# Row sums of the softmax by transposes and a sum on VectorE, in place of one-column products

## The chip, the cores and the metric

One NeuronCore of a Trainium2 chip runs the whole program. The metric is the device time of one execution in microseconds (us), the median over several runs. The engines are TensorE (matrix products into PSUM, the profile's PE, with its weight loads as PEld), VectorE (DVE), ScalarE (ACT), GpSimd (POOL) and SyncE (SP, which here issues all transfers). They run side by side, each in program order, and wait for each other by semaphores.

## The reference

`x` holds 2048 tokens of 128 numbers. The reference does three residual steps: half a grouped expert layer, an attention layer, and half the expert layer again, each on a layer norm of `x`. The change lies in the attention layer, which has 16 heads of size 64:

```
q = x @ wq.T;  latent = x @ w_kv_down.T;  k, v = latent @ w_k_up.T, latent @ w_v_up.T
q, k = rope(q), rope(k)
scores = q @ k.T / sqrt(64) + causal            # per head, 2048 x 2048
probs  = softmax(scores)                        # exp(s - max) / row sum
out    = (probs @ v) @ wo.T
```

The row sum is the denominator of the softmax: for each head and query the sum of the exponentials over all keys.

## The kernel before

The attention works on pairs of heads, eight of them one after the other; a hardware loop runs over pairs 1 to 6, the first and the last are written out. Within a pair there are four units, b = 0 to 3, one for each block of 512 queries. A unit has 4b + 4 steps, one for each block of 128 keys up to the diagonal, so a pair has 40 steps. In a step TensorE makes the transposed scores of both heads (keys on the partitions, queries along the free axis; L852, L854, and L858 for the causal mask), ScalarE takes the exponential into `probs` (L1116), GpSimd adds `probs` of both heads into `rowacc` (L556), and on every second step TensorE multiplies two steps' `probs` with the latent values into bank 6 (L835).

So `rowacc[:, b % 2, h, :]` holds, after a unit, 128 partial sums per query, one on each partition. They are added over the partitions by the task "rowsum": eight products, one for each head h and tile tt of 128 queries, with 128 columns of `rowacc` as the stationary operand and a column of ones as the moving one (L818). That puts the sums of 128 queries onto the partitions, one column each in bank 7. VectorE takes the reciprocal into `rinv` (L1355). The task "outproj" of the same query block multiplies `o_sb` with the output weights (L805), and VectorE adds it into `x_sb`, scaled by `rinv` (L1368).

Beside the steps stand tasks, and an order written out by hand, PLAN, says at which step of which unit each is done, ahead of the probs products of the step or behind them. Every engine walks the same list. The tasks:

- "proj blk kind": rotary queries (kind 0) or keys (kind 1) of a block are projected by three products (L769); ScalarE turns the halves (L1090).
- "split blk kind": VectorE finishes the rotary embedding of that projection by five operations (L1325, L1327, L1330, L1334, L1336); the last one frees the bank. SP then moves the parts by sixteen transfers a block (L446), first those of the queries, then those of the keys. The transfers of a block for the next pair also wait until the scores of unit 3 have got past that block's keys.
- "max blk tt c": scores of 128 queries against 512 keys for both heads (L779, with L782 on the diagonal), of which VectorE takes the row maximum (L1343).
- "colmax" and "shift": the maxima are put together (L1350), transposed into bank 7 (L791), and written by ScalarE into `q_sides` as what the scores are shifted by (L1098).
- "rowsum" and "outproj", as above, for the unit before.
- "weights": VectorE makes the low parts of the next pair's weights (L1246).

Tasks "proj", "max" and "outproj" write PSUM through two pairs of banks, 2 and 3, 4 and 5, in turn; here these are called the alternating banks. `own_duo` makes TensorE wait, before such a task, until VectorE has read what the last use of that pair of banks left there (the task two places before); `duo_free` counts that, and `duo_full` tells the readers that a task is done. `Count` numbers the uses. Around the row sums the order is this (a bar parts what stands ahead of the probs products from what stands behind; VectorE's own tasks in brackets):

- Unit 0, step 2: max 2 0 1, max 2 0 2 | rowsum. Step 3: max 2 2 0, outproj | max 2 1 0.
- Unit 1, step 0: proj 3 0 | (split 3 0). Step 1: rowsum | max 2 1 1. Step 2: | proj 3 1, (split 3 1).
- Unit 2, step 1: max 3 0 2 | (weights 0), max 3 0 1. Step 2: max 3 0 3 | rowsum. Step 3: max 3 1 3, outproj | max 3 2 1.
- Unit 3, step 1: (split 0 0) | proj 1 0, (split 0 1). Step 2: rowsum | (split 1 0). Step 3: outproj | proj 1 1. Step 6: max 0 0 0 | max 0 3 0, max 0 1 0.

The proj, split and max tasks of unit 3 prepare the next pair, so the last pair has none of them; nor has it "weights". The row sum of the last unit of all is done behind the loop, among the first products of the second expert layer.

Of the kernel before, what the change touches and what calls it, by code (L numbers as in the profile page):

```python
# [25 lines left out]
AX_X = mybir.AxisListType.X  # L26

P = 128
# [70 lines left out]
def for_next(task, b):  # L99
    return task[0] in PREPARING and (b == 3 or b == 2 and task[0] in ("weights", "proj"))  # L100
# [17 lines left out]
def done_in(p):  # L118

    if p < 0:  # L120
        return tasks_ahead()
    if p == PAIRS:
        return [(TAIL, ("rowsum",)), (TAIL, ("outproj",))]
    return [(at, t) for b in range(NC) for at, t in in_order(b) if done_here(t, b, p == 0, p == PAIRS - 1)]


# [18 lines left out]
        return p * each + (first - each)  # L145


DUO = Count(lambda t: t[0] in ("max", "proj", "outproj"))
ROPES = Count(lambda t: t[0] == "proj")
SPLITS = Count(lambda t: t[0] == "split")  # L150
SHIFTS = Count(lambda t: t[0] == "shift")
ROWSUMS = Count(lambda t: t[0] == "rowsum")
DUO_LAST = DUO.at[PAIRS, TAIL, "outproj"]
DUO_FIRST = DUO_LAST % 2

# [23 lines left out]
def proj_of(blk, kind, pair):  # L179

    at = next(at for b in range(NC) for at, t in in_order(b) if t == ("proj", blk, kind))
    return at, pair - 1 if for_next(("proj",), at[0]) else pair


def outproj_of(blk):
# [67 lines left out]
def macaron_kernel(nc, x_in, wq, w_kv_down, w_k_up, w_v_up, wo, controller, f1, bias, f2,  # L253
                   rope_cos, rope_sin, tie, out):
    persistent, ffn_memory, attn_memory = ExitStack(), ExitStack(), ExitStack()
    with persistent:
# [59 lines left out]
        with attn_memory:  # L316
            def ab(name, shape, dtype=F32):
                return sb(name, shape, dtype, attn_memory)

            xT_hi = ab("xT_hi", [P, S], F32R)  # L320
            xT_lo = ab("xT_lo", [P, S], F32R)
            cos_sb = ab("cos_sb", [P, S])
            sin_sb = ab("sin_sb", [P, S])
            rope_a = ab("rope_a", [P, 2, 512])
            unused = ab("unused", [P, 4, 512])
            parts = ab("parts", [P, 2, 2, 2, 512], F32R)
            hi, lo = parts[:, :, :, 0, :], parts[:, :, :, 1, :]
            q_sides = ab("q_sides", [P, 2, 2, S], F32R)
            q_split = q_sides[:, 0, :, :]
            q_shift = q_sides[:, 1, :, :]  # L330
            k_sides = ab("k_sides", [P, 2, 2, S], F32R)
            k_twice = k_sides[:, 0, :, :]
            k_ones = k_sides[:, 1, :, :]
            latent = ab("latent", [P, NT, LAT])
            probs = ab("probs", [P, 4, 2, 512])
            rowacc = ab("rowacc", [P, 2, 2, 512])
            rinv = ab("rinv", [P, 8])
            o_sb = ab("o_sb", [P, 2, 512])
            row_max = ab("row_max", [P, 2, TPC, 2, NC])
# [133 lines left out]
        def _(pool):  # L473
# [61 lines left out]
            def pair_steps(p, last_pair):  # L535
                for b in range(NC):
                    for i in range(UNIT_STEPS[b]):
                        if b > 0 and i == 0:
                            continue
                        n = STEPS * p + UNIT_START[b] + i  # L540
                        q0 = 128 * max(i - 4 * b, 0)
                        slot = probs[:, (UNIT_START[b] + i) % 4, :, :]
                        pool.wait_ge(exp_done, 2 * (n + 1))
                        acc = rowacc[:, b % 2, :, q0:512]
                        if i == 0:

                            wait(pool, rowsum_mm, 4 * p - 1)
                            before = zero_col[:, :].unsqueeze(2).broadcast_to([P, 2, 512])
                        elif b > 0 and i == 1:

                            wait(pool, rowsum_mm, 4 * p + b - 1)
                            before = probs[:, UNIT_START[b] % 4, :, :]
                        else:
                            pool.wait_ge(acc_done, accs_until(p, b, i - 1))
                            before = acc
                        nc.gpsimd.tensor_tensor(acc, slot[:, :, q0:512], before, ALU.add).then_inc(acc_done, 1)  # L556
                        if last_pair and b == NC - 1 and i in (7, 9):
                            low_parts_xn(1, (i - 7) // 2)
# [11 lines left out]
        def _(pe):  # L570
# [186 lines left out]
            def task(at, t, p):  # L757
# [27 lines left out]
                elif t[0] == "shift":  # L785

                    pe.wait_ge(max_ready, 4 * pair + t[1] + 1)
                    wait(pe, shift_ready, 2 * SHIFTS(at, p))
                    wait(pe, rinv_ready, ROWSUMS(at, p))
                    for tt in range(TPC):  # L790
                        last = nc.tensor.transpose(psum[0:SHIFT_ROWS, 7, P * tt:P * tt + P], max_col[:, tt, :],  # L791
                                                   ident[:, :])
                    last.then_inc(shift_mm, 1)
                elif t[0] == "rowsum":

                    row_sums(accs_until(p, b, -1), b + 1, 2 * SHIFTS(at, p), ROWSUMS(at, p))
# [12 lines left out]

            def row_sums(accs, b, shifts_read, sums_read):  # L810

                pe.wait_ge(acc_done, accs)

                wait(pe, shift_ready, shifts_read)
                wait(pe, rinv_ready, sums_read)
                for h in range(2):
                    for tt in range(TPC):
                        last = nc.tensor.matmul(psum[:, 7, TPC * h + tt:TPC * h + tt + 1],  # L818
                                                rowacc[:, b % 2, h, P * tt:P * tt + P], ones_col[:, :],
                                                start=True, stop=True)  # L820
                last.then_inc(rowsum_mm, 1)

# [102 lines left out]
            pv(PAIRS, 0, -1)  # L925

            dispatch(1, range(0, 2))
            row_sums(ACCS * PAIRS, 1, 2 * SHIFTS.total, ROWSUMS.total - 1)
            dispatch(1, range(2, 4))

            pe.wait_ge(logit_sum, NC + 3)
# [239 lines left out]
        def _(dve):  # L1171
# [136 lines left out]
            def task(at, t, p):  # L1308
# [42 lines left out]
                                         row_max[:, :, :, t[1] % 2, 0:t[1] + 1], AX_X).then_inc(max_ready, 1)  # L1351
                elif t[0] == "rowsum":
                    before = 4 * p + b - 1
                    dve.wait_ge(rowsum_mm, before + 1)
                    nc.vector.reciprocal(rinv[:, :], psum[:, 7, 0:8]).then_inc(rinv_ready, 1)  # L1355
                    dve.wait_ge(rinv_ready, before + 1)
                elif t[0] == "outproj":

                    before = 4 * p + b - 1
# [51 lines left out]
            task(TAIL, ("rowsum",), PAIRS)  # L1411
            copy_dispatched(1, (3,))
            task(TAIL, ("outproj",), PAIRS)
            copy_dispatched(1, (5,))
# [44 lines left out]
```

## Time and profile before

| | |
|---|---|
| timed runs | 1212.59, 1213.8, 1217.93 us; median 1213.8 us |
| profiled execution | 1222.77 us, of which the span of the profiled instructions is 1220.8 us |
| granted TensorE clock, mean over the span | 0.942 |
| TensorE (PE) busy | 1086.3 us, 89% of the span |
| TensorE weight loads (PEld) busy | 668.1 us, 55% |
| VectorE busy | 777.6 us, 64% |
| ScalarE busy | 538.6 us, 44% |
| GpSimd busy | 639.9 us, 52% |

Busy times of the engines lie beside each other. A granted clock of 1.00 is TensorE's upper level, 2.4 GHz, and 0.50 the lower, 1.2 GHz. Times in timelines count from the start of the span. The pair that is read most closely runs from 541 to 667 us.

### The profile page before, as it was taken

How to read it: one execution, taken by the hardware profiler on the slowest of the kernel's cores; microseconds unless marked ns; L12 is line 12 of the kernel's file. 1: busy time of each engine (PE TensorE's matmuls, PEld its weight loads, DVE VectorE, ACT ScalarE, POOL GpSimd, SP SyncE). 2: the span in 40 equal slices, each digit the busy share in tenths (PEclk: the TensorE clock that was granted, in tenths of full speed). 3: DMA queues.
4: the chain of work that ended last, by engine and by line, in shares of the span. 5: the costliest groups of instructions: out<-in, count | busy, mean ns of one | idle time of the engine just before them, and what ended most of it. 6: DMA issues, size and time to landing. Idle time of an engine off the chain costs nothing.

```text
span 1220.8 us, 18986 instructions
## 1 busy us (share of the span) xinstructions
PE 1086.3 (89%) x6334; PEld 668.1 (55%) x6334; DVE 777.6 (64%) x1251; ACT 538.6 (44%) x1026; POOL 639.9 (52%) x339
## 2 busy tenths in 40 slices
PE   4786699899989999899989998999899989998857
PEld 3575455556555655466536654665466555555436
DVE  8568576556755676567555756476647664774575
ACT  3643244443354435343444454344434444335644
POOL 3312146564566456645664566455754666465720
PEclk9795599998998999999999999999989999998999
DMA  7023320242024101411041204220422033200211
GB/s 228 2 70 75 81 52 1 56 100 52 1 53 99 39 18 31 110 30 35 12 111 32 52 0 103 51 52 0 100 55 52 0 80 75 52 1 1 94 46 35
DMA packets 44522, 65.21 MB, mean 53 GB/s; under 512 B 11104, under 2 KB 16448, under 8 KB 44224
## 3 DMA queue, kind: packets, MB, share of 16 engines
q1 hardware_dynamic: 44480, 64.65, 21.9%
q8 instruction: 26, 0.43, 0.1%
q14 instruction: 16, 0.13, 0.0%
HBM read 13.24 MB, written 1.05 MB: 12 GB/s over the span
## 4 chain that ended last, share of the span: by engine, by line
PE 68%; DVE 12%; SPq 8%; ACT 5%; issue 4%; DMA 3%; POOL 1%; ACTq 0%; DVEq 0%; POOLq 0%
PE psum L835 17%; PE psum L779 11%; PE psum L852 10%; PE psum L854 8%; SPq L446 8%; PE psum L818 5%; DVE row_max L1343 4%; PE psum L769 3%; PE psum L805 3%; PE psum L708 2%; DMA k_sides<-parts 2%; PE psum L858 1%; PE psum L782 1%; ACT probs L1116 1%; PE psum L791 1%
## 5 line engine op out<-in xcount | busy, mean ns | idle before, releaser
L556 POOL TENSOR_TENSOR rowacc<-probs,rowacc 128x1024 f32<-128x1024 f32 (+3 forms) x264 | 521.4, 1975 | 253.8 <-ACT probs L1116 245.1
L1116 ACT ACTIVATE probs<-psum 128x512 f32<-128x512 f32 (+3 forms) x640 | 314.8, 530 | 484.4 <-PE psum L854 309.6
L1343 DVE TENSOR_REDUCE row_max<-psum 128x2 f32<-128x1024 f32 (+3 forms) x320 | 330.5, 1062 | 200.8 <-PE psum L782 103.0
L835 PE MATMUL psum<-probs,latent 128*64 128x512 f32 (+3 forms) x1280 | 278.8, 557 | 0.0
L852 PE MATMUL psum<-q_sides,k_sides 128*128 128x512 f32 (+3 forms) x640 | 264.9, 414 | 14.1 <-ACT probs L1116 12.9
L779 PE MATMUL psum<-k_sides,q_sides 128*128 128x512 f32 (+3 forms) x640 | 221.5, 428 | 54.6 <-DMA k_sides<-parts 33.0
L854 PE MATMUL psum<-q_sides,k_sides 128*128 128x512 f32 (+3 forms) x640 | 237.2, 371 | 0.0
L779 PEld LDWEIGHTS psum<-k_sides,q_sides 128*128 128x128 f32 x640 | 115.9, 201 | 124.7 <-issue 71.4
L852 PEld LDWEIGHTS psum<-q_sides,k_sides 128*128 128x128 f32 x640 | 124.1, 194 | 106.2 <-issue 46.4
L835 PEld LDWEIGHTS psum<-probs,latent 128*64 128x64 f32 x1280 | 79.9, 140 | 124.5 <-issue 99.9
L854 PEld LDWEIGHTS psum<-q_sides,k_sides 128*128 128x128 f32 x640 | 123.4, 193 | 13.5 <-issue 0.7
L556 POOL TENSOR_TENSOR rowacc<-probs 128x1024 f32<-128x1024 f32 x24 | 57.2, 2384 | 130.9 <-ACT probs L1116 130.9
L1325 DVE TENSOR_TENSOR rope_a<-psum,cos_sb 128x512 f32<-128x512 f32 x64 | 45.2, 706 | 89.9 <-ACT psum L1090 88.9
L1090 ACT COPY psum<-psum 64x512 f32<-64x512 f32 x128 | 71.4, 558 | 52.5 <-PE psum L769 49.8
L1368 DVE SCALAR_TENSOR_TENSOR x_sb<-psum,rinv,x_sb 128x128 f32<-128x128 f32 x256 | 71.9, 344 | 10.9 <-PE psum L805 9.8
L818 PEld LDWEIGHTS psum<-ones_col,rowacc 128*128 128x128 f32 x512 | 61.8, 194 | 3.8 <-ACT q_sides L1098 2.1
L818 PE MATMUL psum<-ones_col,rowacc 128*128 128x1 f32 x512 | 60.8, 248 | 1.5 <-ACT q_sides L1098 1.3
L782 PE MATMUL psum<-causal_bf,ident_bf 128*128 128x128 bf16 x256 | 60.2, 240 | 0.0
L858 PE MATMUL psum<-causalT_bf,ident_bf 128*128 128x128 bf16 x256 | 59.8, 234 | 0.0
L1330 DVE TENSOR_TENSOR psum<-psum,rope_a 128x512 f32<-128x512 f32 x64 | 44.8, 700 | 7.0 <-DVE psum L1327 0.5
L556 POOL TENSOR_TENSOR rowacc<-probs,zero_col 128x1024 f32<-128x1024 f32 x8 | 15.1, 1892 | 60.9 <-ACT probs L1116 60.9
L1334 DVE CAST parts<-psum 128x512 fp32r<-128x512 f32 x64 | 44.3, 692 | 3.4
(110 smaller groups left out, 1001.6 us busy)
## 6 DMA issues: line engine op xcount, KB each, us to landing
q_sides<-parts SPq DMA_DIRECT2D x128, 128.0 KB, 2.4
k_sides<-parts SPq DMA_DIRECT2D x128, 128.0 KB, 2.4
q_sides<-parts SPq DMA_DIRECT2D x128, 64.0 KB, 2.0
k_sides<-parts SPq DMA_DIRECT2D x128, 64.0 KB, 2.0
f_sb<-in_L_ffn_f_dram SPq DMA_DIRECT2D x2, 2048.0 KB, 8.9
x_sb<-in_L_attn_x_dram SPq DMA_DIRECT2D x4, 256.0 KB, 3.7
cos_sb<-in_rope_cos_dram SPq DMA_DIRECT2D x4, 256.0 KB, 3.1
sin_sb<-in_rope_sin_dram SPq DMA_DIRECT2D x16, 64.0 KB, 2.8
```

The costliest lines, as they stand in the source:

```text
L446: sp.dma_start(at_.bitcast(F32), of_.bitcast(F32)).then_inc(qk_ready[blk], 16)
L556: nc.gpsimd.tensor_tensor(acc, slot[:, :, q0:512], before, ALU.add).then_inc(acc_done, 1)
L779: last = nc.tensor.matmul(psum[:, bank + 1 - h, 0:n], q_split[:, h, q0:q0 + P], k_twice[:, h, 512 * c:512 * c + n], start=True, stop=c < blk)
L782: last = nc.tensor.matmul(psum[:, bank + 1 - h, n - P:n], ident_bf[:, :], causal_bf[:, :], start=False, stop=True)
L818: last = nc.tensor.matmul(psum[:, 7, TPC * h + tt:TPC * h + tt + 1], rowacc[:, b % 2, h, P * tt:P * tt + P], ones_col[:, :], start=True, s ...
L835: last = nc.tensor.matmul(psum[64 * h:64 * h + 64, 6, q0:512], latent[:, i, :], probs[:, (UNIT_START[b] + i) % 4, h, q0:512], start=i == 0 ...
L852: nc.tensor.matmul(psum[:, h, q0:512], k_twice[:, h, keys], q_split[:, h, cols], start=True, stop=False)
L854: done = nc.tensor.matmul(psum[:, h, q0:512], k_ones[:, h, keys], q_shift[:, h, cols], start=False, stop=i < 4 * b)
L858: done = nc.tensor.matmul(psum[:, h, q0:q0 + P], ident_bf[:, :], causalT_bf[:, :], start=False, stop=True)
L1116: nc.scalar.activation(probs[:, (UNIT_START[b] + i) % 4, h, q0:512], psum[:, h, q0:512], ACT.Exp, scale=DH ** -0.5).then_inc(exp_done, 1)
L1343: nc.vector.reduce_max(row_max[:, :, tt, blk % 2, c:c + 1], psum[:, 2 + 2 * turn:4 + 2 * turn, 0:n], AX_X).then_inc(duo_free[turn], 1)
L1368: added = nc.vector.scalar_tensor_tensor(out=tok, in0=psum[:, 2 + 2 * turn + h, P * tt:P * tt + P], scalar=rinv[:, TPC * h + tt:TPC * h + ...
```

## The change

The task "rowsum" no longer multiplies with a column of ones into bank 7. It transposes the eight 128x128 blocks of `rowacc` into an alternating pair of banks (head h into the h-th bank of the pair), and VectorE sums each block along the free axis there into the new `sums`, and takes the reciprocal from `sums`. With that "rowsum" is a user of the alternating banks, between its neighbours in the same list. The waits for bank 7 (the row sum for the shift's reading, the shift for the reciprocal) go; GpSimd's waits go over to the new semaphore. The row sum behind the loop stays as it was, under the name "last_rowsum".

```diff
-DUO = Count(lambda t: t[0] in ("max", "proj", "outproj"))
+DUO = Count(lambda t: t[0] in ("max", "proj", "rowsum", "outproj"))
...
+            sums = ab("sums", [P, 8])
...
-                            wait(pool, rowsum_mm, 4 * p + b - 1)
+                            if not (isinstance(p, int) and p == 0 and b == 1):
+                                pool.wait_ge(duo_full, duo_use(rowsum_in(b - 1), p) + 1)
...
-                    wait(pe, rinv_ready, ROWSUMS(at, p))
...
-                    row_sums(accs_until(p, b, -1), b + 1, 2 * SHIFTS(at, p), ROWSUMS(at, p))
+                    pe.wait_ge(acc_done, accs_until(p, b, -1))
+                    bank = own_duo(at, p)
+                    for h in range(2):
+                        for tt in range(TPC):
+                            last = nc.tensor.transpose(psum[:, bank + h, P * tt:P * tt + P],
+                                                       rowacc[:, (b + 1) % 2, h, P * tt:P * tt + P], ident[:, :])
+                    last.then_inc(duo_full, 1)
...
-                    dve.wait_ge(rowsum_mm, before + 1)
-                    nc.vector.reciprocal(rinv[:, :], psum[:, 7, 0:8]).then_inc(rinv_ready, 1)
-                    dve.wait_ge(rinv_ready, before + 1)
+                    turn = duo_turn(at, p)
+                    dve.wait_ge(duo_full, duo_use(at, p) + 1)
+                    nc.vector.reduce_sum(sums[:, :], psum[:, 2 + 2 * turn:4 + 2 * turn, :].rearrange(
+                        "q h (t k) -> q (h t) k", k=P), AX_X).then_inc(duo_free[turn], 1)
+                    dve.wait_ge(duo_free[turn], same_duo_before(at, p) + 1)
+                    if not (isinstance(p, int) and p == 0 and b == 1):
+                        last, in_pair = (outproj_of(b - 2), p) if b > 0 else (outproj_of(2), p - 1)
+                        dve.wait_ge(duo_free[duo_turn(last, in_pair)], same_duo_before(last, in_pair) + 1)
+                    nc.vector.reciprocal(rinv[:, :], sums[:, :]).then_inc(rinv_ready, 1)
+                    dve.wait_ge(rinv_ready, before + 1)
```

## Rows read from the trace of the kernel before

**Rows 1.** The page: busy time of each engine, and the chain by engine and line.

```profile
PE 1086.3 (89%) x6334; PEld 668.1 (55%) x6334; DVE 777.6 (64%) x1251; ACT 538.6 (44%) x1026; POOL 639.9 (52%) x339
...
PE 68%; DVE 12%; SPq 8%; ACT 5%; issue 4%; DMA 3%; POOL 1%; ACTq 0%; DVEq 0%; POOLq 0%
PE psum L835 17%; PE psum L779 11%; PE psum L852 10%; PE psum L854 8%; SPq L446 8%; PE psum L818 5%; DVE row_max L1343 4%; PE psum L769 3%; PE psum L805 3%; PE psum L708 2%; DMA k_sides<-parts 2%; PE psum L858 1%; PE psum L782 1%; ACT probs L1116 1%; PE psum L791 1%
```

**Rows 2.** Waits of TensorE, 541 to 667 us: total us, times, longest.

```profile
PE psum L779 <- DMA k_sides<-parts: 4.6, 2, 2.5
```

**Rows 3.** Timeline of TensorE, unit 1: start us, us, engine, line, operation, tiles, count.

```profile
540.67 1.84 PE L818 MATMUL psum<-ones_col,rowacc 128*128 128x1 f32 x16
542.44 0.87 PE L835 MATMUL psum<-probs,latent 128*64 128x256 f32 x8
543.24 0.73 PE L779 MATMUL psum<-k_sides,q_sides 128*128 128x512 f32 x2
```

**Rows 4.** Timeline of TensorE: fp32 transposes of the second expert layer.

```profile
1205.11 3.68 PE L733 MATMUL psum<-ident,interT 128*128 128x128 f32 x32 [1.20 <-DVE interT L1269]
```

**Rows 5.** Groups by line and form, whole span: count, busy us, mean ns.

```profile
L1343 DVE TENSOR_REDUCE row_max<-psum 128x2 f32<-128x1024 f32 x224 | 268.4, 1222 | 113.2 <-PE psum L779 96.2 <-PE psum L782 15.4
...
L1202 DVE TENSOR_REDUCE best<-logits 128x16 f32<-128x512 f32 x8 | 5.5, 686 | 0.3
```

**Rows 6.** Timeline of unit 0, TensorE and VectorE, 526.5 to 535.7 us.

```profile
529.75 1.56 DVE L1343 TENSOR_REDUCE row_max<-psum 128x2 f32<-128x1024 f32 x2 [2.09 <-PE psum L779]
...
530.24 1.95 PE L818 MATMUL psum<-ones_col,rowacc 128*128 128x1 f32 x16 [0.21 <-ACT q_sides L1098]
...
532.04 0.30 PE L852 MATMUL psum<-q_sides,k_sides 128*128 128x128 f32 x1
```

**Rows 7.** Timeline of VectorE, unit 1: last operation of split 3 0.

```profile
544.09 0.69 DVE L1336 TENSOR_TENSOR parts<-psum,parts 128x512 fp32r<-128x512 f32 x1
```

**Rows 8.** Timelines of unit 2: TensorE (row sum) and VectorE (maxima).

```profile
568.16 1.90 PE L818 MATMUL psum<-ones_col,rowacc 128*128 128x1 f32 x16
...
568.55 1.54 DVE L1343 TENSOR_REDUCE row_max<-psum 128x2 f32<-128x1024 f32 x2
```

**Rows 9.** Timeline of VectorE, unit 3: reciprocal, first and last operation of split 1 0.

```profile
606.03 0.21 DVE L1355 RECIPROCAL rinv<-psum 128x8 f32<-128x8 f32 x1 [4.34 <-PE psum L818]
606.37 0.69 DVE L1325 TENSOR_TENSOR rope_a<-psum,cos_sb 128x512 f32<-128x512 f32 x1
...
609.23 0.69 DVE L1336 TENSOR_TENSOR parts<-psum,parts 128x512 fp32r<-128x512 f32 x1
```

**Rows 10.** Timeline of TensorE, unit 3: row sum, outproj, first max of next pair.

```profile
604.15 1.84 PE L818 MATMUL psum<-ones_col,rowacc 128*128 128x1 f32 x16
...
606.97 1.16 PE L805 MATMUL psum<-w_out,o_sb 64*128 64x128 f32 x16
...
618.94 0.33 PE L779 MATMUL psum<-k_sides,q_sides 128*128 128x128 f32 x1 [2.04 <-DMA k_sides<-parts]
```

**Rows 11.** Timeline of SP, 524 to 660 us: transfers of next pair's first block.

```profile
607.07 5.17 SPq L446 DMA_DIRECT2D q_sides<-parts  x8
```

**Rows 12.** Busy time by stretch (PE, PEld, DVE, ACT, POOL), granted clock, DMA; then TensorE's timeline.

```profile
1206.00:1213.00 7.00, 7.00 (x109) 6.27 (x108) 4.74 (x7) 3.29 (x6) 0.00 (x0) 1.00 0.01 2
635.20:638.60 3.40, 3.40 (x10) 0.76 (x8) 0.73 (x1) 1.15 (x2) 2.02 (x1) 0.50 0.32 73
532.80:536.20 3.40, 3.40 (x21) 2.26 (x22) 1.66 (x3) 0.33 (x2) 0.72 (x1) 0.50 0.00 0
618.90:622.30 3.40, 3.36 (x19) 2.43 (x19) 2.25 (x3) 0.94 (x2) 1.63 (x1) 1.00 0.00 0
...
633.93 0.73 PE L779 MATMUL psum<-k_sides,q_sides 128*128 128x512 f32 x2 [2.54 <-DMA k_sides<-parts]
635.72 3.35 PE L835 MATMUL psum<-probs,latent 128*64 128x512 f32 x8
642.84 1.94 PE L835 MATMUL psum<-probs,latent 128*64 128x512 f32 x8
```

More of the change, by code:

```diff
@@ L122, in done_in @@
     if p == PAIRS:
-        return [(TAIL, ("rowsum",)), (TAIL, ("outproj",))]
+        return [(TAIL, ("last_rowsum",)), (TAIL, ("outproj",))]
     return [(at, t) for b in range(NC) for at, t in in_order(b) if done_here(t, b, p == 0, p == PAIRS - 1)]
@@ L151 @@
 SHIFTS = Count(lambda t: t[0] == "shift")
-ROWSUMS = Count(lambda t: t[0] == "rowsum")
 DUO_LAST = DUO.at[PAIRS, TAIL, "outproj"]
@@ L182, in proj_of, with rowsum_in @@
     return at, pair - 1 if for_next(("proj",), at[0]) else pair
+def rowsum_in(b):
+    return next(at for at, t in in_order(b) if t[0] == "rowsum")
 def outproj_of(blk):
@@ L545, in pair_steps @@
                         if i == 0:
-                            wait(pool, rowsum_mm, 4 * p - 1)
+                            if not (isinstance(p, int) and p == 0):
+                                pool.wait_ge(duo_full, duo_use(rowsum_in(3), p - 1) + 1)
                             before = zero_col[:, :].unsqueeze(2).broadcast_to([P, 2, 512])
                         elif b > 0 and i == 1:
-                            wait(pool, rowsum_mm, 4 * p + b - 1)
+                            if not (isinstance(p, int) and p == 0 and b == 1):
+                                pool.wait_ge(duo_full, duo_use(rowsum_in(b - 1), p) + 1)
                             before = probs[:, UNIT_START[b] % 4, :, :]
@@ L808, in task, with last_row_sums @@
                     last.then_inc(duo_full, 1)
[L810 to L815, printed above, removed]
+            def last_row_sums():
+                pe.wait_ge(acc_done, ACCS * PAIRS)
+                pe.wait_ge(shift_ready, 2 * SHIFTS.total)
                 for h in range(2):
@@ L818, in row_sums @@
                         last = nc.tensor.matmul(psum[:, 7, TPC * h + tt:TPC * h + tt + 1],
-                                                rowacc[:, b % 2, h, P * tt:P * tt + P], ones_col[:, :],
+                                                rowacc[:, 1, h, P * tt:P * tt + P], ones_col[:, :],
                                                 start=True, stop=True)
@@ L927, in _ @@
             dispatch(1, range(0, 2))
-            row_sums(ACCS * PAIRS, 1, 2 * SHIFTS.total, ROWSUMS.total - 1)
+            last_row_sums()
             dispatch(1, range(2, 4))
@@ L1353, in task @@
                     before = 4 * p + b - 1
-                    dve.wait_ge(rowsum_mm, before + 1)
+                    turn = duo_turn(at, p)
[8 more added lines that the diff above has]
+                    dve.wait_ge(rinv_ready, before + 1)
+                elif t[0] == "last_rowsum":
+                    dve.wait_ge(rowsum_mm, 1)
                     nc.vector.reciprocal(rinv[:, :], psum[:, 7, 0:8]).then_inc(rinv_ready, 1)
-                    dve.wait_ge(rinv_ready, before + 1)
+                    dve.wait_ge(rinv_ready, 4 * PAIRS)
                 elif t[0] == "outproj":
@@ L1410, in _ @@
             copy_dispatched(1, (1,))
-            task(TAIL, ("rowsum",), PAIRS)
+            task(TAIL, ("last_rowsum",), PAIRS)
             copy_dispatched(1, (3,))
```

## The prediction

> **What bounds the kernel now.** I read the page first: engine shares, then the chain of waits. TensorE is busy for 89% of the span and carries 68% of the chain; VectorE is busy for 64% [rows 1]. The line of the one-column products (L818) has 5% of the chain, so the row sums do lie on the path. Next come TensorE's waits over one head pair, 541 to 667 us: some 8 us in all, of which 4.6 us are two waits for the transfers of the next pair's keys [rows 2]. So between those two places TensorE runs without a pause, and whatever makes it late there stays. Then I read the timeline of TensorE and VectorE around each of the four row sums of a pair. The pairs repeat every 126 us almost to the hundredth of a microsecond, so one pair stands for all.
>
> **TensorE's own cost.** A row sum is sixteen passes (eight fp32 products, two each); the next instruction starts 1.77 us after the first [rows 3]. The replacement is eight fp32 transposes of 128 columns, one pass each; 32 of that kind took 3.68 us [rows 4], so eight take 0.92 us. That is 0.8 us less, and 31 of the 32 row sums are changed: at most 25 us gained.
>
> **VectorE's own cost.** The reciprocal stays. In front of it comes a sum over 1024 PSUM elements with eight results. The nearest row, a maximum over 1024 with two results, takes 1.22 us; 512 elements with sixteen results take 0.69 us, so the number of results adds nothing visible [rows 5]. I take 1.22 us, 38 us in all. VectorE has that much idle time; the question is only who waits for it.
>
> **The banks.** A task in the alternating banks waits until the task two places before it has been read by VectorE. Inserting the row sum R does three things: R waits for the task before the last one; the task after R now waits for the task just before R, which earlier had one task more of time; the next one waits for R's own sum. All other distances stay. So each row sum has its own bill. Two waits fall away, R's for ScalarE's read of bank 7 (0.21 us in unit 0 [rows 6]) and the shift's for the reciprocal; GpSimd's wait for the row sum is met a whole unit before it is asked, as before, and nothing new is issued on SP.
>
> Unit 0: R now waits for "max 2 0 1". VectorE starts the two maxima at 529.75 and ends the first at 530.98 [rows 6]. R starts at 531.05 in place of 530.24 and ends at 531.97, where 532.04 was. -0.1 us, seven times: -0.7. (Without the bank wait it would be -0.8 each; with a maximum that comes 0.5 us later, +0.4.) The output projection behind it needs R's sum, which ends at 533.4, before TensorE gets there.
>
> Unit 1: the order is proj 3 0, R, max 2 1 1. Before, max 2 1 1 waited for nothing. Now it needs the bank of proj 3 0, which is free when the split of proj 3 0 ends: 544.09 + 0.69 = 544.78 [rows 7]. TensorE would get there at 542.4 (543.24 less the 0.8 saved [rows 3]) and stands for 2.5 us. Max 2 1 1 starts at 544.9: +1.7 us, eight times: +13.6. Queued behind it on TensorE are the scores of step 2 and proj 3 1, and behind that ScalarE's copies and the next split, all later by the same 1.7. VectorE does R's sum directly behind the split, until 546.0; proj 3 1 needs that bank only at 546.6, so it adds nothing.
>
> Unit 2: R needs the bank of max 3 0 1, whose reduction starts at 568.55 and ends at 569.78, because low weights sit ahead of it on VectorE. R started at 568.16 [rows 8]; now at 569.85, and ends at 570.8 where 568.16 + 1.77 = 569.9 was: +0.9 us, seven times +6.3. In the last pair there are no such weights: -0.6.
>
> Unit 3: the order is proj 1 0, R, outproj, proj 1 1. The outproj now needs the split of proj 1 0. On VectorE this split stands behind the row sum: the reciprocal ran at 606.03, the split from 606.37 to 609.92 [rows 9]. With R's transposes done at 605.25, the sum until 606.5 and the reciprocal behind it, the split runs from 606.95 to 610.5. TensorE has finished the scores of step 3 at 606.2 and waits until 610.6 for an outproj that started at 606.97 [rows 10]: +3.6 us. Not all of it is kept. The transfers of the next pair's first block are released by those scores (SP started at 607.07 [rows 11]) and come 0.8 us earlier; TensorE stood idle for 2.04 us before max 0 0 0 at 618.94 to wait for them [rows 10], and that idle time pays back 2.0. Max 0 0 0 starts at 620.5: +1.6 us. The next block's transfers hang on the scores right behind it, so they move along. Seven times +11.2; the last pair has no proj in this unit, so it keeps -0.8. If the split were not late the unit would give -0.8; if nothing were paid back, +3.6.
>
> Sum: -0.7 + 13.6 + 6.3 - 0.6 + 11.2 - 0.8 = +29.0 us.
>
> **The clock.** After a 2.54 us wait (633.93 [rows 12]) the granted clock of the next 3.4 us was 0.50, that is 1.2 GHz, and eight products of L835 took 3.35 us in place of 1.94: 1.4 us lost. After the 2.04 us wait at 618.94 it stayed at 1.00. The new wait in unit 3 is 4.4 us, so I charge 1.4 us in seven pairs, 9.8. The one in unit 1 (2.5 us) is like the one that lost the clock; I charge five of eight, 7.0. In unit 0 the clock fell behind the one-column products (532.80 [rows 12]); the shorter transposes may spare this in two of seven, -2.8. Together +14, with bounds of 0 (no fall) and +34 (a fall behind all 24 row sums of units 1 to 3).
>
> Do transposes hold the clock up? From 1206 to 1213 us TensorE did nothing but fp32 transposes and small products, 109 passes in all, at a granted 1.00, which is 2.4 GHz [rows 12]; so I let them count as work. The Trainium skill ("TensorE: Matmul & The Clock Gate", Part 4, PE-mode transpose) speaks against this: it says that transposes don't count as busy in the same way and that the full clock doesn't come on in them. By that rule every row sum would be an idle stretch; the trace, as far as it goes, disagrees.
>
> **The sum.** +29 + 14 = +43 us. The profiled execution took 1222.8 us (span 1220.8 and 2.0 around it) and would become 1266; it was 9 us above the median of the timed runs, 1213.8. I put the same difference on the median: 1257 us.
>
> **Rivals.**
> 1. Bank waits without the clock. The waits come as above, but TensorE is released sooner or the clock stays: 1213.8 + 12 to 29 = 1226 to 1243. The lower end is the sum without unit 3's late split: -0.7 + 13.6 + 6.3 - 0.6 - 8 x 0.8 = +12. For it: the 2.04 us wait at 618.94 left the clock at 1.00 [rows 12]. Against it: the wait in unit 3 is twice as long. Chance 0.17.
> 2. Transposes are idle time to the clock. Each row sum is then followed by a slow stretch; the seven of unit 0 are slow already, 24 others lose 1.4 us: 29 + 34 = +63, 1277 us. For it: the one-column products of unit 0 were followed by 0.50. Against it: 1206 to 1213 us. Chance 0.13. The page named above would have it so.
> 3. Faster: the saving on TensorE decides. If VectorE were through with the two splits before TensorE asks (unit 1: before 542.4, unit 3: before 606.2), only the shorter work is left, 31 x 0.8 = 25 us: 1189 us. For it: VectorE is idle for over 4 us before the reciprocal in unit 3 [rows 9]. Against it: VectorE works in program order, and both splits end over 2 us later than that. Chance 0.06.
> 4. No change: gains and waits cancel, which needs unit 3 to give back nearly everything and unit 1 half. Chance 0.05.
>
> My forecast, 1243 to 1270 around 1257, has 0.59. About 0.5% (6 us) can be told from no change here. Faster 0.06, same 0.05, slower 0.89. For eight in ten I take 1228 (most of rival 1) to 1284 (rival 2 with half of unit 3's 2.0 us not paid back in its seven pairs, +7).
>
> **What would show it.** Right: TensorE idle for about 2.5 us before max 2 1 1 in unit 1 and 4.4 us before the outproj of unit 3, both ended by the split's last instruction on VectorE; 1.7 us before the transposes of unit 2, ended by a maximum; no wait for the transfers before max 0 0 0; eight transposes in 0.92 us; a granted 0.50 behind the wait of unit 3. Wrong: an outproj in unit 3 that starts near 606 us of the pair's time, or transposes that take over 1.7 us, or a clock that drops behind row sums that had no wait.

## The result and the profile after

The changed kernel takes 1244.7 us (median of 1244.25 to 1245.05) against 1213.2 us before: 1.0252 times as long, with a 95% interval of 1.0224 to 1.0279. That is 31.5 us more, where +43 was forecast. The profiled execution has a span of 1242.9 us, 22.1 more than the one of before, which took 1222.77 us and so was 9.6 us above this median.

The page of the changed kernel, busy time of each engine and the chain of waits:

```profile
PE 1053.6 (85%) x6086; PEld 633.7 (51%) x6086; DVE 816.7 (66%) x1282; ACT 538.3 (43%) x1026; POOL 639.7 (51%) x339
...
PE 65%; DVE 20%; ACT 5%; issue 5%; SPq 2%; DMA 1%; POOL 1%; DVEq 0%; ACTq 0%
```

TensorE is busy for 33 us less than in [rows 1] and the kernel is longer: the work saved is there, and waits took its place. VectorE's share of the chain has gone from 12% to 20%; SP's has gone from 8% to 2%, which fits with one of the two waits for transfers of [rows 2] being replaced by waits for VectorE.

The four row sums of one pair, in TensorE's timeline of the changed kernel (L805 are the transposes, L785 "max", L816 the outproj, L844 the probs products, L861 the scores; in brackets the idle time ahead and what ended it):

```profile
541.59 1.06 PE L805 MATMUL psum<-ident,rowacc 128*128 128x128 f32 x8 [1.09 <-DVE row_max L1352]
544.06 1.16 PE L816 MATMUL psum<-w_out,o_sb 64*128 64x128 f32 x16 [0.35 <-DVE sums L1365]
...
549.91 1.03 PE L805 MATMUL psum<-ident,rowacc 128*128 128x128 f32 x8
550.88 0.87 PE L844 MATMUL psum<-probs,latent 128*64 128x256 f32 x8
554.16 0.70 PE L785 MATMUL psum<-k_sides,q_sides 128*128 128x512 f32 x2 [2.41 <-DVE parts L1345]
...
580.52 1.06 PE L805 MATMUL psum<-ident,rowacc 128*128 128x128 f32 x8 [1.57 <-DVE row_max L1352]
581.34 0.48 PE L861 MATMUL psum<-q_sides,k_sides 128*128 128x512 f32 x1
...
615.68 1.04 PE L805 MATMUL psum<-ident,rowacc 128*128 128x128 f32 x8
622.05 2.08 PE L816 MATMUL psum<-w_out,o_sb 64*128 64x128 f32 x16 [4.16 <-DVE parts L1345]
624.05 3.68 PE L844 MATMUL psum<-probs,latent 128*64 128x512 f32 x8
...
634.59 0.22 PE L785 MATMUL psum<-k_sides,q_sides 128*128 128x128 f32 x1
```

The eight transposes hold TensorE for 0.97 us in unit 1 (549.91 to 550.88) and 0.82 us in unit 2 (580.52 to 581.34), where sixteen passes held it for 1.77 [rows 3]. Behind them in unit 1 stands the 2.41 us wait for the split of proj 3 0, and ahead of the outproj of unit 3 the 4.16 us wait for the split of proj 1 0. Max 0 0 0 at 634.59 no longer waits for transfers, as it did in [rows 10]. The waits ahead of the transposes, 1.09 us in unit 0 and 1.57 us in unit 2, are both for a maximum. All transposes and VectorE's new sum (groups by line and form, whole span):

```profile
L805 PE MATMUL psum<-ident,rowacc 128*128 128x128 f32 x248 | 32.5, 274 | 18.8 <-DVE row_max L1352 18.7 <-POOL rowacc L562 0.2
...
L1365 DVE TENSOR_REDUCE sums<-psum 128x8 f32<-128x1024 f32 x31 | 37.9, 1222 | 38.4 <-PE psum L805 38.4
```

The sum costs 1.222 us, to the nanosecond the mean of the maximum it was sized by [rows 5]. VectorE in unit 3 of the same pair:

```profile
616.75 1.23 DVE L1365 TENSOR_REDUCE sums<-psum 128x8 f32<-128x1024 f32 x1 [3.54 <-PE psum L805]
618.10 0.20 DVE L1371 RECIPROCAL rinv<-sums 128x8 f32<-128x8 f32 x1
618.44 0.69 DVE L1334 TENSOR_TENSOR rope_a<-psum,cos_sb 128x512 f32<-128x512 f32 x1
...
621.30 0.69 DVE L1345 TENSOR_TENSOR parts<-psum,parts 128x512 fp32r<-128x512 f32 x1
```

This answers [rows 9]: the split starts 2.76 us after the first transpose (2.22 us after the first product before) and ends at 621.99; the outproj starts 0.06 us later.

The granted clock of the changed kernel by stretch (busy us and count of PE, PEld, DVE, ACT, POOL, then the granted clock):

```profile
554.20:557.60 3.40, 3.40 (x15) 2.48 (x17) 2.37 (x3) 2.15 (x5) 1.00 (x1) 1.00 0.49 113
624.60:628.00 3.40, 3.40 (x9) 0.81 (x6) 1.82 (x7) 0.00 (x0) 0.00 (x0) 0.50 0.70 160
649.50:652.90 3.40, 3.40 (x14) 1.53 (x14) 1.23 (x1) 1.09 (x2) 1.79 (x2) 1.00 0.13 28
674.60:678.00 3.40, 3.40 (x19) 1.90 (x16) 3.37 (x10) 0.44 (x1) 0.00 (x0) 1.00 0.00 0
...
163.80:167.20 3.40, 3.40 (x9) 2.24 (x7) 1.51 (x2) 2.65 (x5) 2.13 (x1) 0.51 0.74 168
```

In this pair only the wait of unit 3 cost the clock. It stayed at 1.00 behind unit 1's wait, behind the wait for the second block's transfers (2.31 us, ending at 649.50; [rows 12] had 0.50 there), and behind the row sum of unit 0 (again 0.50 in [rows 12]). The other loop pairs agree. In the first pair, which stands ahead of the loop, unit 1's wait (2.38 us, ending at 162.57) did cost it: that is the last row.

Where the time went, stage by stage. The table gives the time from the start of the first score product of one step to that of another (L852 of before and its counterparts), read from the timelines, as the mean of pairs 1 to 6; in brackets the us that the granted clock was 0.50.

| stage | before | changed | difference |
|---|---|---|---|
| unit 0 | 14.32 (4.6) | 12.54 (0) | -1.78 |
| unit 1, steps 0 to 3 | 10.45 (0) | 11.83 (0) | +1.38 |
| unit 1, steps 4 to 7 | 13.95 (0) | 13.95 (0) | 0 |
| unit 2, steps 0 to 3 | 12.48 (0) | 13.37 (0) | +0.89 |
| unit 2, steps 4 to 11 | 24.06 (0) | 24.06 (0) | 0 |
| unit 3, steps 0 to 2 | 6.80 (0) | 6.08 (0) | -0.72 |
| unit 3, steps 3 to 6 | 15.07 (0.6) | 19.44 (6.8) | +4.37 |
| unit 3, steps 7 to 15 | 29.18 (2.3) | 28.29 (0) | -0.89 |
| pair | 126.3 (7.4) | 129.6 (6.8) | +3.3 |

A pair has as much time at the lower clock as before; it has moved from unit 0 and the end of unit 3 to the new wait.

Ahead of unit 1 of the first pair the change alters no task and no order, and neither do the edits below. Yet this part took 155.5 to 155.8 us in the profiled executions of the kernel before, the changed one, work_alone and halves_bank7, and 148.8 to 150.6 in the other five, with 10 to 20 us less at the lower clock; why is open. So some 6 us between two whole times can come from there, and the stages tell more. The median of before also lay between 1213.2 and 1216.2 us in the series of runs below.

### The profile page after: what moved, and what is told of

The parts are those of the page before. It is cut to its first block, busy times and chain, and to the rows that moved or that the text cites. A ratio compares the mean times of both kernels' runs of the same rounds, so it can differ in the third digit from the quotient of the medians.

```text
span 1242.9 us, 18599 instructions
## 1 busy us (share of the span) xinstructions
PE 1053.6 (85%) x6086; PEld 633.7 (51%) x6086; DVE 816.7 (66%) x1282; ACT 538.3 (43%) x1026; POOL 639.7 (51%) x339
## 4 chain that ended last, share of the span: by engine, by line
PE 65%; DVE 20%; ACT 5%; issue 5%; SPq 2%; DMA 1%; POOL 1%; DVEq 0%; ACTq 0%
PE psum L844 19%; PE psum L785 10%; PE psum L861 9%; PE psum L863 7%; DVE row_max L1352 6%; PE psum L775 4%; PE psum L816 3%; PE psum L714 3%; SPq L450 2%; PE psum L805 2%; ACT psum L1099 2%; ACT probs L1125 2%; DVE psum L1339 2%; DVE parts L1343 2%; DVE parts L1345 1%
## 5 line engine op out<-in xcount | busy, mean ns | idle before, releaser
L844 PE MATMUL psum<-probs,latent 128*64 128x512 f32 (+3 forms) x1280 | 280.4, 560 | 0.0
L861 PE MATMUL psum<-q_sides,k_sides 128*128 128x512 f32 (+3 forms) x640 | 263.2, 412 | 14.9 <-ACT probs L1125 13.6
L785 PE MATMUL psum<-k_sides,q_sides 128*128 128x512 f32 (+3 forms) x640 | 215.8, 420 | 58.7 <-DVE parts L1345 24.7
L861 PEld LDWEIGHTS psum<-q_sides,k_sides 128*128 128x128 f32 x640 | 122.9, 192 | 109.6 <-ACT probs L1125 49.3
L785 PEld LDWEIGHTS psum<-k_sides,q_sides 128*128 128x128 f32 x640 | 114.1, 198 | 124.3 <-issue 103.8
L844 PEld LDWEIGHTS psum<-probs,latent 128*64 128x64 f32 x1280 | 79.6, 139 | 124.2 <-issue 99.5
L863 PEld LDWEIGHTS psum<-q_sides,k_sides 128*128 128x128 f32 x640 | 122.1, 191 | 13.1 <-issue 0.7
L816 PE MATMUL psum<-w_out,o_sb 64*128 64x128 f32 x512 | 43.6, 317 | 31.8 <-DVE parts L1345 29.1
L1365 DVE TENSOR_REDUCE sums<-psum 128x8 f32<-128x1024 f32 x31 | 37.9, 1222 | 38.4 <-PE psum L805 38.4
L816 PEld LDWEIGHTS psum<-w_out,o_sb 64*128 64x128 f32 x512 | 37.2, 217 | 42.2 <-DVE parts L1345 27.6
L805 PE MATMUL psum<-ident,rowacc 128*128 128x128 f32 x248 | 32.5, 274 | 18.8 <-DVE row_max L1352 18.7
```

Of the source, the lines that this page charges most:

```text
L785: last = nc.tensor.matmul(psum[:, bank + 1 - h, 0:n], q_split[:, h, q0:q0 + P], k_twice[:, h, 512 * c:512 * c + n], start=True, stop=c < blk)
L844: last = nc.tensor.matmul(psum[64 * h:64 * h + 64, 6, q0:512], latent[:, i, :], probs[:, (UNIT_START[b] + i) % 4, h, q0:512], start=i == 0 ...
L861: nc.tensor.matmul(psum[:, h, q0:512], k_twice[:, h, keys], q_split[:, h, cols], start=True, stop=False)
L863: done = nc.tensor.matmul(psum[:, h, q0:512], k_ones[:, h, keys], q_shift[:, h, cols], start=False, stop=i < 4 * b)
```

## The experiments

The theory (the place): the loss comes from the place of the row sum in the turn of the alternating banks, because its neighbours there wait for VectorE; the work itself is cheaper. The rivals: VectorE's added sum of 1.22 us is the loss wherever it stands; or the clock is.

**work_alone.** The kernel before, with transposes and sum in bank 7 under the old waits. It leaves out the sums of the first head: the bank holds four transposes, and those of the second head go over them.

```diff
-                        last = nc.tensor.matmul(psum[:, 7, TPC * h + tt:TPC * h + tt + 1],
-                                                rowacc[:, b % 2, h, P * tt:P * tt + P], ones_col[:, :],
-                                                start=True, stop=True)
+                        last = nc.tensor.transpose(psum[:, 7, P * tt:P * tt + P],
+                                                   rowacc[:, b % 2, h, P * tt:P * tt + P], ident[:, :])
...
+                    nc.vector.reduce_sum(sums[:, :].rearrange("q (h t) -> q h t", h=2),
+                                         psum[:, 7, :].rearrange("q (t k) -> q t k", k=P).unsqueeze(1)
+                                         .broadcast_to([P, 2, TPC, P]), AX_X).then_inc(sums_ready, 1)
```

> The work of the change without its place: the eight transposes and VectorE's sum over 1024 elements are done for all 31 row sums, but in bank 7 with the old waits, outside the alternating banks (the second four transposes go over the first four and the sum reads the bank twice, so both heads get the second head's sums). If the bank waits are the loss, nothing waits here and the shorter work is left: 31 x 0.8 = 25 us less than before, 1188 us; if the granted clock in unit 0 also stays up behind transposes, another 7 x 1.4 = 10 us less, 1178 us. If VectorE's added 1.2 us is the loss, it is lost here too: about 1240 us.

Measured: 1181.5 us, 0.9719 (0.9699 to 0.9740) of before. VectorE's sum is not the loss: all of it is in this kernel, 34 us ahead of the one before and 63 ahead of the changed one. But the gain isn't what "31 x 0.8" says either. By stage, a pair takes 122.2 us, 4.1 less than before: 3.05 of it in unit 0 (11.27, with no time at the lower clock, against 14.32 with 4.6 us of it), 0.97 in unit 2's first steps (11.51), some 0.4 in all of unit 3, and nothing in unit 1, whose first steps take 10.50 against 10.45 and whose others take 0.30 longer.

**u3_early.** The changed kernel, unit 3's row sum ahead of proj 1 0.

```diff
-     ("split 0 0", "proj 1 0, split 0 1"), ("rowsum", "split 1 0"),
+     ("split 0 0", "split 0 1, rowsum, proj 1 0"), ("", "split 1 0"),
```

> The changed kernel with one edit: in unit 3 the row sum goes ahead of proj 1 0, so that the outproj no longer has proj 1 0 two places ahead of it but the row sum. If the wait for split 1 0 is the loss of unit 3, the 4.16 us wait ahead of the outproj is gone and the fall of the clock behind it too: 7 x (4.1 + 0.8) = 34 us less at most, 7 x 3.4 = 24 us less if the clock falls behind the wait for the transfers instead, as before: 1211 to 1221 us. If VectorE's added work is the loss, the wait only moves: over 1238 us.

Measured: 1239.5 us, 1.0194 (1.0161 to 1.0227) of before: some 5 us gained, where 24 to 34 were expected. TensorE's timeline of unit 3 and SP's first transfer, and at the end rows of VectorE, ScalarE and TensorE in the last pair:

```profile
734.13 1.09 PE L805 MATMUL psum<-ident,rowacc 128*128 128x128 f32 x8
737.67 0.50 PE L861 MATMUL psum<-q_sides,k_sides 128*128 128x512 f32 x1 [0.81 <-ACT probs L1125]
738.82 1.16 PE L816 MATMUL psum<-w_out,o_sb 64*128 64x128 f32 x16
...
750.85 0.32 PE L785 MATMUL psum<-k_sides,q_sides 128*128 128x128 f32 x1 [2.16 <-DMA k_sides<-parts]
...
738.92 5.17 SPq L450 DMA_DIRECT2D q_sides<-parts  x8
...
1116.08 1.22 DVE L1365 TENSOR_REDUCE sums<-psum 128x8 f32<-128x1024 f32 x1 [12.21 <-PE psum L805]
1122.19 1.28 ACT L987 ACT_TABLE_LOAD   x1 [6.54 <-DVE var_eps L1190]
1125.66 0.79 PE L861 MATMUL psum<-q_sides,k_sides 128*128 128x512 f32 x1 [8.68 <-ACT probs L1125]
```

The time is in the range put down for the rival (over 1238), but the wait has not moved to another read by VectorE: the 4.16 us wait is gone, as the theory says. What it had covered is back: 2.16 us of waiting for the transfers, with the granted clock at 0.51 in the 3.4 us from 751.8 on, and steps 7 to 15, with 3.7 us at the lower clock, take 29.94 where the changed kernel takes 28.29 with none. Nor do the transfers start earlier than before: the scores of step 3 now wait 0.81 us for ScalarE, whose exponentials stand behind its copies of proj 1 0. SP starts 4.79 us after the row sum took the place where proj 1 0 had been; before it was 4.64 after that proj (602.43 to 607.07). So the wait in unit 3 was real, and in the loop pairs nearly all of it stood in for other waiting: a pair takes 128.70 us, 0.88 less than in the changed kernel.

The last pair loses 6.5 us that were not expected: steps 0 to 2 of its unit 3 take 14.15 us, in the changed kernel 7.64. The statistics of the next layer norm stand there on VectorE, now behind the row sum. VectorE sits idle for 12.21 us until the transposes come, ScalarE waits 6.54 us for the statistics ahead of its next exponentials, and TensorE waits 8.68 us for those, in the changed kernel 2.12.

**u1_early.** The changed kernel, unit 1's row sum ahead of proj 3 0.

```diff
-    [("proj 3 0", "split 3 0"), ("rowsum", "max 2 1 1"),
+    [("rowsum, proj 3 0", "split 3 0"), ("", "max 2 1 1"),
```

> The changed kernel with one edit: in unit 1 the row sum goes ahead of proj 3 0. If the wait of max 2 1 1 for split 3 0 is the loss of unit 1, the 2.41 us wait is gone in all eight pairs: 8 x 2.4 = 19 us less, 1225 us. If VectorE's added 1.2 us decides, proj 3 1 or the split is late by as much in its place: 1240 us or more.

Measured: 1234.0 us, 1.0148 (1.0126 to 1.0170) of before, 10.7 less than the changed kernel and not 19. TensorE's timeline:

```profile
668.99 1.03 PE L805 MATMUL psum<-ident,rowacc 128*128 128x128 f32 x8
669.78 0.48 PE L775 MATMUL psum<-xT_hi,w_hi 128*128 128x512 f32 x1
...
672.38 0.73 PE L785 MATMUL psum<-k_sides,q_sides 128*128 128x512 f32 x2
675.64 0.50 PE L775 MATMUL psum<-xT_hi,w_hi 128*128 128x512 f32 x1 [1.61 <-DVE parts L1345]
```

Max 2 1 1 waits no more, but proj 3 1 does, for the same split. From proj 3 0 to proj 3 1 it is 5.86 us here and was 5.88 before (539.05 to 544.93, without an idle stretch, because the row sum lay inside). This chain, proj 3 0, ScalarE's copies, the split, proj 3 1, is the path of unit 1; a row sum in bank 7 between its ends costs nothing (10.45 and 10.50 us, before and work_alone), and one ahead of it costs its whole 0.8 us (11.26). The stage's 11.26 us is 0.57 less than the changed kernel's; with 1.8 us in the first pair, where the clock stays up, all eight make 5.7 us. Of the rest the edit explains nothing: of the 10.4 us between the two spans, 5.8 lie ahead of unit 1 of the first pair. This span has some 114 us at the lower clock and the changed kernel's some 134, and 17 us of the difference lie in that part.

**all_moved.** The changed kernel with both edits above, and:

```diff
-    [..., ("shift 1", ""), ("max 2 0 1, max 2 0 2", "rowsum"), ...
+    [..., ("shift 1", "rowsum"), ("max 2 0 1, max 2 0 2", ""), ...
...
-    [..., ("max 3 0 2", "weights 0, max 3 0 1"), ("max 3 0 3", "rowsum"),
+    [..., ("max 3 0 2", "max 3 0 1"), ("max 3 0 3", "weights 0, rowsum"),
```

> The changed kernel with all four row sums at places where the two neighbours in the alternating banks are read early: unit 0 behind the shift, unit 1 ahead of proj 3 0, unit 2 behind max 3 0 3 with the low weights after that maximum on VectorE, unit 3 ahead of proj 1 0. If the bank waits are the whole loss, what is left is the shorter work: 1213 - 25 = 1188 us, down to 1178 us if the clock falls less often. If VectorE's added work counts by itself, above 1213 us.

Measured: 1229.8 us, 1.0099 (1.0073 to 1.0124) of before. A miss by 42 us, and a time that the rival would have as well (above 1213); work_alone speaks against the rival. Unit 0 gains 0.56 us on the changed kernel (11.98). In unit 2 the low weights, now ahead of the sum on VectorE, make the outproj late, which costs more than the wait they were moved away from (its first steps take 14.86 us against 13.37, 2.3 us of them at the lower clock; 13.78 in the pairs where the clock stays up):

```profile
568.90 1.07 PE L805 MATMUL psum<-ident,rowacc 128*128 128x128 f32 x8 [0.17 <-DVE row_max L1352]
...
573.16 1.16 PE L816 MATMUL psum<-w_out,o_sb 64*128 64x128 f32 x16 [1.83 <-DVE sums L1365]
```

The last pair loses the same 6.5 us as in u3_early. In units 1 and 2 every place that was tried in the alternating banks leaves a wait for VectorE of 1.6 us or more, and in unit 0 two are left, of 0.22 and 0.46 us. So for these units the theory stands in a sharper form: it is not one unlucky order, but two more reads by VectorE that TensorE has to await at each row sum. Unit 3 is the exception: at its early place TensorE awaits no read by VectorE, and what is lost there is lost to the transfers. That no order in these banks would do is not shown.

**halves_bank7.** The whole computation, outside the alternating banks: one task for each head, four transposes into bank 7 and a sum over 512 elements.

```diff
-    ... ("rowsum", "max 2 1 1"), ("", "proj 3 1, split 3 1"), ...
+    ... ("rowsum 0", "max 2 1 1"), ("rowsum 1", "proj 3 1, split 3 1"), ...
...
+                    wait(pe, sums_ready, ROWSUMS(at, p))
+                    for tt in range(TPC):
+                        last = nc.tensor.transpose(psum[:, 7, P * tt:P * tt + P],
+                                                   rowacc[:, (b + 1) % 2, h, P * tt:P * tt + P], ident[:, :])
```

> The whole reference is computed. The row sum is two tasks, one for each head: four transposes into bank 7 and a sum over 512 elements, the second half a step or more behind the first, outside the alternating banks. If the alternating banks are the loss and the shorter work the gain, it comes out as work_alone did (1181 us), at most 8 us above it for the extra waits on bank 7: 1181 to 1190 us. If work_alone was only fast because its sums were not the right ones or VectorE's order there was a lucky one, it is above 1205 us.

Measured: 1205.5 us, 0.9923 (0.9892 to 0.9953) of before, 15 above the range and at the mark from which work_alone would have been luck. The trace and the next run speak against luck. The second halves wait in two places for VectorE to read the first; in unit 1:

```profile
537.85 0.60 PE L803 MATMUL psum<-ident,rowacc 128*128 128x128 f32 x4
542.61 0.66 PE L803 MATMUL psum<-ident,rowacc 128*128 128x128 f32 x4 [1.77 <-DVE sums L1365]
```

The first half is ready at 538.5, but VectorE sums it only behind the whole of split 3 0.

**halves_moved.** The same with the first halves where VectorE is free to read them.

```diff
-    [("proj 3 0", "split 3 0"), ("rowsum 0", "max 2 1 1"), ("rowsum 1", "proj 3 1, split 3 1"),
+    [("proj 3 0, rowsum 0", "split 3 0"), ("rowsum 1", "max 2 1 1"), ("", "proj 3 1, split 3 1"),
...
-    ... "weights 0, max 3 0 1"), ("max 3 0 3", "rowsum 0"), ("rowsum 1, max 3 1 3, outproj", ...
+    ... "rowsum 0, weights 0, max 3 0 1"), ("max 3 0 3", "rowsum 1"), ("max 3 1 3, outproj", ...
```

> The whole reference is computed. As halves_bank7, but with the halves where VectorE reads the first one before TensorE wants the second: in unit 1 the first half directly behind proj 3 0, so that VectorE's sum falls into its wait for ScalarE's copies, and in unit 2 the first half ahead of the low weights. If the second halves' waits (1.77 us in unit 1, 1.04 us in unit 2 of halves_bank7) are all that parts it from work_alone, units 1 and 2 get back 1.0 and 1.2 us a pair: 1205 - 17 = 1188 us. If the rest was the clock or chance, it stays at 1200 us or more.

Measured: 1185.1 us, 0.9750 (0.9718 to 0.9782) of before: 28 us faster than the kernel before and 60 faster than the changed one, with the whole computation. Unit 1's first steps take 10.55 us and unit 2's 11.45, as in work_alone (10.50 and 11.51). TensorE's waits in this kernel show no sum and no transposes any more (total us, times, longest); the transfers are in front:

```profile
PE psum L781 <- DMA k_sides<-parts: 31.8, 14, 3.3
```

**products_in_banks.** The changed kernel with one-column products at the same places of the turn, and a copy of eight numbers in place of the sum.

```diff
-                            last = nc.tensor.transpose(psum[:, bank + h, P * tt:P * tt + P],
-                                                       rowacc[:, (b + 1) % 2, h, P * tt:P * tt + P], ident[:, :])
+                            last = nc.tensor.matmul(psum[:, bank, TPC * h + tt:TPC * h + tt + 1],
+                                                    rowacc[:, (b + 1) % 2, h, P * tt:P * tt + P], ones_col[:, :],
+                                                    start=True, stop=True)
...
+                    nc.vector.tensor_copy(sums[:, :], psum[:, 2 + 2 * turn, 0:8]).then_inc(duo_free[turn], 1)
```

> The changed kernel with the one-column products of before in place of the transposes, but in the alternating banks at the same places of the order; VectorE copies eight numbers (0.2 us) in place of the sum over 1024. If the place is the loss, it is as slow as the changed kernel or slower: the sixteen passes cost 0.8 us more in units 0 and 2, seven pairs each, +11 us, unit 3 is released about 0.3 us earlier, -2 us: 1253 us. If one-column products are what lets the clock fall in unit 0 (granted 0.50 there in every pair before, 1.00 in the changed kernel), the fall is back and costs 7 x 1.5 = 10 us more: 1263 us. If VectorE's sum is the loss, it is faster than the changed kernel, below 1235 us.

Measured: 1310.6 us, 1.0778 (1.0713 to 1.0842) of before, 66 us above the changed kernel. Over the span:

```profile
core 0: 1305.8 us, clock 0.900
```

The changed kernel's mean granted clock is 0.946. The direction was as expected and the size far off: a loop pair has 27.3 us at the lower clock against 6.8. Unit 3 has 6.8 in both. Units 0, 1 and 2 have 6.8 each here and none in the changed kernel, although the waits in the same places are no longer: 1.09, 1.60 and 1.57 us against 1.09, 2.41 and 1.57. TensorE at the three row sums, and three stretches with their granted clock:

```profile
695.22 2.07 PE L805 MATMUL psum<-ones_col,rowacc 128*128 128x1 f32 x16 [1.09 <-DVE row_max L1353]
...
707.28 1.84 PE L805 MATMUL psum<-ones_col,rowacc 128*128 128x1 f32 x16
...
711.53 1.19 PE L785 MATMUL psum<-k_sides,q_sides 128*128 128x512 f32 x2 [1.60 <-DVE parts L1346]
...
740.53 2.93 PE L805 MATMUL psum<-ones_col,rowacc 128*128 128x1 f32 x16 [1.57 <-DVE row_max L1353]
...
696.80:700.20 3.40, 3.40 (x17) 2.75 (x19) 1.06 (x3) 0.56 (x2) 0.73 (x1) 0.51 0.00 0
710.50:713.90 3.40, 2.37 (x6) 1.92 (x7) 2.27 (x5) 0.35 (x2) 0.71 (x1) 0.50 0.26 58
741.20:744.60 3.40, 3.40 (x15) 3.21 (x15) 0.37 (x2) 0.03 (x1) 0.60 (x1) 0.50 0.00 0
```

In unit 0 the clock falls late in the passes, in unit 1 behind them, in unit 2 already 0.7 us into them, so there the passes alone can't be the reason. Over all pairs, 22 of the 23 row sums of units 0 to 2 have time at the lower clock in their steps, and 1 of 23 in the changed kernel. The exception is the same in both, unit 1 of the first pair: there the clock fell with the transposes and stayed up with the passes. As the loop pairs repeat each other, these are fewer trials than their number. In the kernel before, the same passes in units 1 and 2, with no wait beside them, cost it in no pair. With that said, sixteen one-column passes went with a fall of the clock where eight transposes beside the same or a longer wait mostly did not, though the passes keep TensorE busy for twice as long.

## Why the prediction came out as it did

**The bank waits: right in place and nearly in size, but for one.** Forecast and measured: 2.5 and 2.41 us ahead of max 2 1 1, ended by the split; 4.4 and 4.16 us ahead of the outproj of unit 3, ended by the split; 1.7 and 1.57 us ahead of unit 2's transposes, ended by a maximum; a start 0.8 us late in unit 0, found as a 1.09 us wait. The transposes were put at 0.92 us and hold TensorE for 0.82 to 0.98; the sum at 1.22 took 1.222. The bills of the stages were +1.7 for unit 1 (+1.38 measured) and +0.9 for unit 2 (+0.89). One wait was put at nothing: in unit 0 the outproj was to find R's sum done, and it waited 0.35 us for it. The 533.4 for the sum was right; but TensorE came to its outproj at 533.63 at the lower clock, with 1.06 us for the max products ahead of it; in the changed kernel, at 1.00, these took 0.71 us and it came earlier than the sum.

**Unit 3: the pay-back was right, one term of it was missing.** That the 2.04 us wait for the transfers would be absorbed was forecast and happened. The wait also covered a loss of clock: the fall behind the second wait for transfers, part of the time before [rows 12], is gone in the changed kernel (-0.89 us a pair in steps 7 to 15). u3_early shows both coming back when the wait goes. In all, unit 3 took 2.8 us more, where 1.6 for the wait and 1.4 for the clock were put; but a fall that cost 2.7 us and one that went, worth some 0.9, stood in the sum as a single one of 1.4, and that the total comes out near is luck.

**The clock: the term that was mis-sized.** It was put at +14 us in the sum. The time at the lower clock is about the same in both, 7.4 and 6.8 us a pair, and within the two spans some 142 and 134 us; as a term it is near zero. Its parts missed in both directions. Unit 3's wait cost more than 1.4 us: the outproj took 2.08 in place of 1.16 and the probs products 3.68 in place of 1.94, 2.7 us together. Unit 1's wait of 2.4 us was to cost the clock in five of eight pairs and did in one, the first. Unit 0's fall was to be spared in two of seven pairs and was spared in all. That alone made unit 0 1.78 us shorter where -0.1 and -0.4 were put: in the kernel before, pairs with 3.4 us more at the lower clock there take 1.65 us longer (15.42 against 13.77), so without any they would take about 12.1, an estimate from these two; the changed kernel's 12.54 is above that, its shorter row sum more than eaten up by the two waits.

Nor do the pairs of the kernel before repeat as closely as the prediction says: the six loop pairs took 124.5 to 129.1 us, the four others 126.05 to 126.11, and the outliers differ in their time at the lower clock (13.7 us in the longest, 3.4 in the shortest). So what the one pair showed of the clock didn't stand for all.

The median rose by 31.5 us. That is within the forecast of 1243 to 1270, 1.7 us above its lower end, and as close to the upper end of the rival "bank waits without the clock" (1243): the waits alone were put at +29. The profiled executions differ by 22.1 us, because the one of before was a long one of its kind, with more time at the lower clock than the changed kernel's; against the 1266 that the prediction gives for it, it took 1244.8.

**Transposes and the clock: the reading was right and should have been carried further.** The rival by which transposes are idle time to the clock asks for a fall behind every row sum. In units 0 to 2 of the changed kernel there was one in 23, and 22 in 23 with one-column products in the same places, at 66 us more in all. The Trainium skill ("TensorE: Matmul & The Clock Gate", Part 4, PE-mode transpose) says that transposes don't count as busy in the same way; these fp32 transposes of 128 columns do not agree with it, with 1 fall against 22. The prediction drew half of this: if transposes hold the clock up, then the seven falls of unit 0 go, and this is a larger gain (some 2.2 us a pair by the estimate above) than the 0.8 us of work.

**The 25 us gain was not all there to be had.** In unit 1 the row sum lay inside the path from proj 3 0 to proj 3 1 and its work cost nothing; L818's 5% of the chain [rows 1] counted it all the same. work_alone and halves_moved win 28 to 34 us nonetheless, most of it in unit 0, where the clock stays up.

What stays open: why a 2.3 to 2.4 us wait cost the clock in some places and not in others; why the part ahead of the first pair's unit 1 took some 6 us less in some kernels; and how the 5 us between u3_early and the changed kernel add up, as 0.88 us a loop pair, 6.5 us lost in the last pair and 6.5 us less ahead of unit 1 of the first pair are all parts of them.

## What to carry to other kernels

An operation that joins a pair of buffers used in turn can cost much more in others' waits than in its own time: list for each place which task now follows which, and when the reader of the one two places before is done. A new wait on the busiest engine can be paid back at the next transfer that it had to await anyway, as in unit 3 here, so taking it away may win little; price the wait with what comes back. An order that is right for the loop can be wrong for the last pass, where other work stands on the same engines. And before replacing an operation on TensorE look at the granted clock around it: the one-column products of unit 0 cost more by the fall behind them (some 2.2 us a pair) than the 0.8 us that the shorter work saves.

## What the runs showed of the hardware

- Sixteen fp32 passes of one column each, beside a wait of 1.1 to 1.6 us, went with a granted 0.50 in units 0, 1 and 2 of every loop pair; eight fp32 transposes of 128 columns in the same places, beside waits of 1.1 to 2.4 us, in none of the changed kernel's (27.3 against 6.8 us a pair), in unit 1 of one loop pair of u3_early and in unit 1 of the changed kernel's first pair.
- Eight fp32 transposes of 128 columns took 0.82 to 0.98 us of TensorE's time, the sixteen one-column passes, at a granted 1.00, 1.70 to 1.81: fewer columns did not make them cheap.
- A sum over 1024 PSUM elements with eight results and a maximum with two have the same mean, 1.222 us.
